# Offset attention and expert dispatch in one block, with a ring of row buffers

**Trace summary.** The page is one execution under the profiler, slowest core; times in us unless marked ns, Lnnn a source line. Parts: engine busy times, 40 slices in busy tenths (PEclk is TensorE's granted clock), DMA queues, the critical chain, the costliest instruction groups (busy, mean ns, idle before and its releaser), DMA issues. The chain is left out here.

```text
span 1535.0 us, 29658 instructions
## 1 busy us (share of the span) xinstructions
PE 1070.5 (70%) x8217; PEld 709.2 (46%) x8217; DVE 906.3 (59%) x2412; ACT 574.5 (37%) x1629; POOL 955.2 (62%) x866
## 2 busy tenths in 40 slices
PE   5438898897631112876653799999999755359996
PEld 4415555555211111554341355555555455348885
DVE  4748888886967894312113678778778343324443
ACT  1329888885100021322111333333332144235553
POOL 4948878874420166777776977768767047725554
PEclk9859999999755555978785999999999855579998
DMA  2221000000620102334336253453343442433331
GB/s 64 50 78 37 1 0 0 0 0 1 159 69 0 7 0 75 71 54 65 56 31 117 48 95 63 79 94 62 79 93 64 80 164 83 140 83 94 98 95 40
DMA packets 160704, 95.58 MB, mean 62 GB/s; under 512 B 100409, under 2 KB 153365, under 8 KB 159492
## 3 DMA queue, kind: packets, MB, share of 16 engines
q1 hardware_dynamic: 141909, 73.26, 21.3%
q0 software_dynamic: 16896, 21.23, 6.8%
q10 hardware_dynamic: 1839, 0.36, 0.1%
HBM read 53.52 MB, written 42.22 MB: 62 GB/s over the span
## 5 line engine op out<-in xcount | busy, mean ns | idle before, releaser
L1937 POOL TENSOR_TENSOR oa_prod_pool<-oa_q,oa_k 128x1680 f32<-128x1680 f32 (+1 forms) x64 | 247.7, 3903 | 83.8 <-ACT oa_q L2154 66.9
L2256 DVE TENSOR_TENSOR oa_prod_dve<-oa_p_q,oa_k 128x1728 f32<-128x1728 f32 (+7 forms) x128 | 151.1, 1224 | 8.7 <-ACT oa_k L2161 8.7
L517 POOL TENSOR_TENSOR at_probs<-at_probs,at_inv_sum 125x500 f32<-125x500 f32 x128 | 127.8, 1019 | 45.0 <-DVE at_inv_sum L797 44.8
L2781 POOL DMA_INDIRECT out_dram<-tp_result,tp_token x80 | 83.1, 1039 | 96.0 <-DVE tp_result L2890 83.8
L1522 POOL DMA_INDIRECT h_rows<-ec_y,ec_rows_out x64 | 102.1, 1596 | 24.3 <-issue 23.0
L1188 POOL TENSOR_TENSOR ch_numbers<-ch_hot_lo,ch_seq_no 125x2048 bf16<-125x2048 bf16 x8 | 42.5, 5315 | 102.7 <-DVE ch_hot_lo L1383 102.7
L2036 PE MATMUL oa_p_zk<-oa_dense,oa_v_ones 125*32 125x125 f32 x1024 | 91.7, 528 | 10.5 <-DMA oa_dense<-diagonals 9.0
L2853 ACT ACTIVATE tp_hidden<-tp_p_hidden,tp_now 128x256 f32<-128x256 f32 x160 | 70.5, 474 | 72.8 <-PE tp_p_hidden L2806 72.8
L717 ACT ACTIVATE at_probs<-at_p_s,at_neg_top 125x125 f32<-125x125 f32 x256 | 91.5, 402 | 0.0
L1613 ACT ACTIVATE ec_hidden<-ec_p_hidden,ec_b_now 128x512 f32<-128x512 f32 x64 | 43.6, 687 | 125.8 <-PE ec_p_hidden L1555 125.6
L714 ACT ACTIVATE at_probs<-at_p_s,at_neg_top 125x125 f32<-125x125 f32 x256 | 72.6, 374 | 42.0 <-DVE at_neg_top L786 41.8
(11 more groups left out here) (352 smaller groups left out, 2628.3 us busy)
## 6 DMA issues: line engine op xcount, KB each, us to landing
tp_rows<-slot_rows SPq DMA_DIRECT2D x40, 258.0 KB, 2.7
oa_dense<-diagonals SPq DMA_DIRECT2D x16, 500.0 KB
diagonals<-oa_probs SPq DMA_DIRECT2D x16, 462.0 KB
oa_dense<-diagonals SPq DMA_DIRECT2D x16, 372.0 KB
experts<-in_m_pack_dram SPq DMA_DIRECT2D x1, 4112.0 KB, 17.3
ec_w<-in_e_w_dram SPq DMA_DIRECT2D x16, 256.0 KB, 3.1
diagonals<-at_zeros SPq DMA_DIRECT2D x2, 1953.1 KB
oa_dense<-diagonals SPq DMA_DIRECT2D x16, 244.0 KB
```

What stands on the lines that cost most here:

```text
L517: pool.tensor_tensor(probs[f][:], probs[f][:], over(inv_sum[:, b, half * HALF:(half + 1) * HALF], L, 2), ALU.mult).then_inc(divided, 1)
L1937: last = pool.tensor_tensor(prod_pool[SLOT[u]][:, a:e, :, lo:L], query_window(q_sb[p], e - a, lo), key_window(p, e - a, first, lo), ALU.mult)
L2256: last = dve.tensor_tensor(prod_dve[SLOT[u]][:, a:e, :, lo:L], query_window(p_q, e - a, lo), key_window(p, e - a, first, lo), ALU.mult)
L2781: pool.indirect_dma_start(out=T.out_rows, out_offset=bass.IndirectOffsetOnAxis(ap=token[a][:, s:s + 1], axis=0), in_=result[a][:, s, :], i ...
```

**Timings so far.**

| | before |
|---|---|
| time, median of 3 | 1537.71 us |
| the profiled execution: time, span | 1536.87 us, 1535.0 us |
| busy in the span: TensorE | 1070.5 us (70%) |
| VectorE | 906.3 us (59%) |
| ScalarE | 574.5 us (37%) |
| GpSimd | 955.2 us (62%) |
| granted TensorE clock, mean | 0.834 |
| granted clock, 1236 to 1360 us | 0.50 |
| GpSimd indirect stores of the dispatch block (L2505) | 64, 972 ns of work each |

**Computes.**

```python
def _L1_attn_ref(x, ...):            # offsets 0..32, 48, 64, 96 (only those below 125 can be valid)
    q, k, v = jnp.split(x @ W_qkv + b_qkv, 3, axis=-1)          # 8 heads of 16
    kg, vg = k[:, :, jc], v[:, :, jc]                            # jc = position - offset
    scores = jnp.einsum('bhnd,bhond->bhon', q, kg * (1 + scale_embed)) / sqrt(16) + bias
    attn = softmax(where(valid, scores, -inf), axis=2)
    out = jnp.einsum('bhon,bhond->bhnd', attn, vg) * if_gain
    return (out_flat * sigmoid(x @ W_gate + b_gate)) @ W_out + b_out

def _L1_ffn_ref(x, ...):
    scores = softmax(x @ Wg + bg)                                # 8 experts
    top_s, top_i = top_k(scores, 1)
    # for each token: relu(x @ W1[e] + b1[e]) @ W2[e] + b2[e] of its own expert e
    return out * top_s

h = h + _L1_attn_ref(_layernorm(h), ...)
h = h + _L1_ffn_ref(_layernorm(h), ...)
```

**Modification.** The two blocks become one. Statistics of finished waves are taken inside the attention loop (waves 0 to 4, one for each two turns; wave 5 in the last turn). After the last group's products the engines take routing steps and attention steps in turn. The rows of all sequences become a ring of four buffers of one wave each; the ring and the expert weights lie where the products were, b2 where the biased scores were, and the routing's PSUM tiles are views of the attention's, partly one where there were two. The expert weights are loaded when the last products are summed. The functions that route, choose and put are otherwise those of before, with the names of their semaphores changed.

```diff
-def stage_offset_attention(T):
+def stage_offset_dispatch(T):
...
+    WB = 2 * GB
+    NW = B // WB
+    RING = 4
+    PROD = 4 * GT
+    PACK = F + F // 128 * D + F // 128
...
+        biased_all = T.sb("oa_biased", [128, NCH * GT])
+        biased = biased_all[:].rearrange("r (c b l) -> r c b l", c=NCH, b=GB)
+        T.expert_b2 = biased_all[:, 0:E * D].rearrange("p (e d) -> p e d", e=E)
+        prods = T.sb("oa_prods", [D, NU * PROD])
+        prod = [prods[:, u * PROD:(u + 1) * PROD].rearrange("d (i b l) -> d i b l", i=4, b=GB) for u in range(NU)]
+        ring_all = prods[:, 0:RING * WB * ROW].rearrange("l (s c) -> l s c", c=ROW)
+        ring = [ring_all[:, i * WB:(i + 1) * WB, :] for i in range(RING)]
+        T.experts = prods[:, RING * WB * ROW:RING * WB * ROW + E * PACK].rearrange("p (e n) -> p e n", e=E)
...
+        f_zT = q_sb
...
+        p_fz = [p_q[:], p_sc[0][:, 0:GT].rearrange("d (b l) -> d b l", b=GB)]
+        p_logits = [p_sc[1][0:L, 2 * WB * E * p:2 * WB * E * (p + 1)].rearrange("l (j b e) -> l j b e", j=2, b=WB)
+                    for p in range(2)]
+        p_place = p_turned[1][0:L, 0:WB * E].rearrange("l (b e) -> l b e", b=WB)
+        p_count = p_turned[0][0:L, 0:E]
...
+            sp.wait_ge(summed, NU * NG)
+            sp.dma_start(T.experts, t["m_pack"]).then_inc(experts_in, 16)
+            sp.wait_ge(turned_made, GB * NG)
+            sp.dma_start(T.expert_b2, t["m_b2"].rearrange("e d -> (e d)").partition_broadcast(128)
+                         .rearrange("p (e d) -> p e d", e=E)).then_inc(experts_in, 16)
+            sp.wait_ge(ends_done, 1)
...
+            def dispatch(w):
+                if w >= RING:
+                    pool.wait_ge(dispatched[w % RING], 16 * WB)
+                    number_tokens(w * WB, slice(w % RING * WB, (w % RING + 1) * WB), WB)
+                pool.wait_ge(h_copied, w + 1)
+                pool.wait_ge(score_done, w + 1)
+                pool.wait_ge(slot_done, w + 1)
+                pool.wait_ge(consts, 11 + max(0, w - RING + 1))
+                for b in range(WB):
+                    pool.indirect_dma_start(out=T.slot_rows,
+                                            out_offset=bass.IndirectOffsetOnAxis(
+                                                ap=slot[:, w * WB + b:w * WB + b + 1], axis=0),
+                                            in_=ring[w % RING][:, b, :], in_offset=None).then_inc(dispatched[w % RING], 16)
...
             with pool.Fori(2, NG // 2 - 1) as k:
                 turn(2 * k, 0)
                 turn(2 * k + 1, 1)
+                final_rstd(k - 2)
             turn(NG - 2, 0)
             turn(NG - 1, 1)
+            final_rstd(NW - 3)
+            pool.wait_ge(summed, NU * (NG - 1) + RING + 1)
+            number_tokens(0, slice(0, RING * WB), RING * WB)
+            pool.wait_ge(padded, 16)
+            for w in range(NW):
+                if w == 2:
+                    final_rstd(NW - 2)
+                if w == 4:
+                    final_rstd(NW - 1)
+                dispatch(w)
...
+            def final_transposes(w):
+                pe.wait_ge(f_z_done, w + 1)
+                if w >= 1:
+                    pe.wait_ge(f_zT_kept, 2 * w)
+                else:
+                    pe.wait_ge(dve_prods, NDVE * NG)
+                    pe.wait_ge(q_kept, NG)
+                    pe.wait_ge(bias_added, NCH * (NG - 1) + 2)
+                for i in range(2):
+                    for b in range(GB):
+                        last = pe.transpose(p_fz[i][:, b, :], ring[w % RING][0:L, i * GB + b, 0:D], T.ident[0:L, 0:L])
+                    last.then_inc(f_zT_made, 1)
...
+            g, even, odd = NG - 1, NG // 2 - 1, NG // 2 - 1
+            final_transposes(0)
+            values_gate(g, 1, 0)
+            turn_scores(g, 0)
+            turn_scores(g, 1)
+            values_gate(g, 1, 1)
+            route(0)
+            turn_scores(g, 2)
+            turn_scores(g, 3)
+            final_transposes(1)
+            places(0)
+            route(1)
+            values(g - 1, 0, even, 0)
+            places(1)
+            gated_transposes(g - 2)
+            turn_sums(g - 1, 0)
+            values(g - 1, 0, even, 1)
+            project_out(g - 2)
+            turn_sums(g - 1, 1)
+            final_transposes(2)
+            route(2)
+            values(g, 1, odd, 0)
+            places(2)
+            gated_transposes(g - 1)
+            turn_sums(g, 0)
+            values(g, 1, odd, 1)
+            project_out(g - 1)
+            turn_sums(g, 1)
+            final_transposes(3)
+            route(3)
+            gated_transposes(g)
+            places(3)
+            project_out(g)
+            for w in range(4, NW):
+                final_transposes(w)
+                route(w)
+                places(w)
...
+            def final_normalize(w):
+                act.wait_ge(f_shift_done, w + 2)
+                if w < RING:
+                    act.wait_ge(summed, NU * (NG - 1) + w + 2)
+                else:
+                    act.wait_ge(dispatched[w % RING], 16 * WB)
+                for b in range(WB):
+                    s = w * WB + b
+                    last = act.activation(ring[w % RING][0:L, b, 0:D], T.H[:, s, :], ACT.Identity,
+                                          bias=f_shift_by[:, s:s + 1], scale=f_rstd[:, s:s + 1])
+                last.then_inc(f_z_done, 1)
...
+            g = NG - 1
+            final_normalize(0)
+            copy_h(0)
+            act.wait_ge(consts, 9)
+            act.wait_ge(summed, NU * (NG - 1) + RING + 1)
+            act.dma_start(ring_all[L:128], over(empty[0:128 - L, :], RING * WB)).then_inc(padded, 16)
+            keep_final_zT(0)
+            keep_vg(g, 1, 0)
+            keep_vg(g, 1, 1)
+            final_normalize(1)
+            exponential(g, 1, 0)
+            exponential(g, 1, 1)
+            exponentials(0)
+            exponential(g, 1, 2)
+            exponential(g, 1, 3)
+            keep_final_zT(1)
+            copy_h(1)
+            final_normalize(2)
+            exponentials(1)
+            keep_raw(g - 1, 0)
+            keep_gatedT(g - 2)
+            keep_raw(g - 1, 1)
+            keep_final_zT(2)
+            copy_h(2)
+            final_normalize(3)
+            exponentials(2)
+            keep_raw(g, 0)
+            keep_gatedT(g - 1)
+            keep_raw(g, 1)
+            keep_final_zT(3)
+            copy_h(3)
+            exponentials(3)
+            keep_gatedT(g)
+            final_normalize(4)
+            for w in range(4, NW):
+                keep_final_zT(w)
+                copy_h(w)
+                if w + 1 < NW:
+                    final_normalize(w + 1)
+                exponentials(w)
...
+            def final_moments(w):
+                T.wait_alone(dve, h_done, 2 * (w + 1))
+                T.wait_alone(dve, f_shift_done, w + 1)
+                for b in range(WB):
+                    dve.bn_stats(f_stats[:, b, :], T.H[:, w * WB + b, :]).then_inc(f_stats_done, 1)
+                T.wait_alone(dve, f_stats_done, WB * (w + 1))
+                for b in range(WB):
+                    dve.bn_aggr(f_mv[:, b, :], f_stats[:, b, :]).then_inc(f_mv_done, 1)
...
+                if final is not None:
+                    final_moments(final)
                 if here(g - 2):
                     divide_and_gate(g - 2, p, 0)
                     divide_and_gate(g - 2, p, 1)
...
             with dve.Fori(2, NG // 2 - 1) as k:
                 turn(2 * k, 0, k)
-                turn(2 * k + 1, 1, k)
-            for g in range(NG - 2, NG + 4):
-                turn(g, g % 2, g // 2)
+                turn(2 * k + 1, 1, k, k - 2)
+            turn(NG - 2, 0, NG // 2 - 1)
+            turn(NG - 1, 1, NG // 2 - 1, NW - 3)
...
+            add_bias(g, 1, 1)
+            add_bias(g, 1, 2)
+            less_maximum(g, 1, 0, NG // 2 - 1)
+            less_maximum(g, 1, 1, NG // 2 - 1)
+            choose(0)
+            less_maximum(g, 1, 2, NG // 2 - 1)
+            less_maximum(g, 1, 3, NG // 2 - 1)
+            score(0)
+            put(0)
+            add_to_h(g - 3)
+            choose(1)
+            score(1)
+            put(1)
+            divide_and_gate(g - 1, 0, 0)
+            divide_and_gate(g - 1, 0, 1)
+            add_to_h(g - 2)
+            final_moments(NW - 2)
+            choose(2)
+            score(2)
+            put(2)
+            divide_and_gate(g, 1, 0)
+            divide_and_gate(g, 1, 1)
+            add_to_h(g - 1)
+            choose(3)
+            score(3)
+            put(3)
+            add_to_h(g)
+            final_moments(NW - 1)
+            for w in range(4, NW):
+                choose(w)
                 score(w)
-                put(w, w % 2)
+                put(w)
...
-          stage_offset_attention, stage_dispatch, stage_top1]
+          stage_offset_dispatch, stage_top1]
...
```

(201 more changed lines are left out.)

305 lines of the change are left out of this document (27 added, 278 removed).

**Effect.** The kernel now needs 3.0% less time.

The changed kernel takes 1490.32 us (median of 4 runs, 1489.27 to 1491.42) against 1537.45 us for the kernel before beside it: ratio 0.9698, 95% interval 0.9686 to 0.9711, or 47.1 us less. The profiled execution took 1489.27 us, with a span of 1487.4 us.

The account below looks back on a forecast made before the run. GpSimd's stores were taken as the bound: start near 1204 us, 81 of stores, some 6 of roots, numbering and waits, 7 of hold-ups, ending near 1298 instead of 1347.7, 50 us earlier: 1488 us, range 1476 to 1504.

Parts of the forecast that it names:

- The stretch of stores: On GpSimd: 64 stores at 1.26 us are 81 us; two roots, the small numbering and waits between waves add some 6.
- What bounds the kernel there: Where the change acts, GpSimd sets the end: 64 indirect stores, each 0.96 us plus 0.30 idle.
- The first store: GpSimd's first indirect store, at 1253.3 us before, was put at about 1204 us, 4 us of it for the loop.
- The cost in the loop: Moments of eight sequences, six times in VectorE's turn in the attention loop: each well under 1 us, 4 us allowed.
- Waits of waves 2 to 4: Wave 2 stands behind the last group's values on TensorE; waves 2 to 4 may hold GpSimd up, 7 us added.
- The ring: The ring of row buffers should not bind, since a buffer is needed again only four waves later.
- The other side: Ring and single buffers let nothing overlap: eight waves of routing and stores in series, 1590 us; chance of slower 0.03.
- The last stage: What follows the stores was to be unchanged, with expert weights loaded beside the stores, well before the end.

**Why the prediction was right.**

The forecast was 1488 us in a range of 1476 to 1504, the measured time is 1490.3. The main cause of the gain is that the first indirect store of the routed rows goes out 22.4 us after the last attention product instead of 65.9, while GpSimd's rate of stores stays the bound until the last one. The mechanism held; that the sum came out within 2.3 us is in part luck, since two errors of 7 us cancel in it. With the stores alone held back until attention had ended, everything else as in the changed kernel, the time was 1523.3 us: 33 of the 47 us gone. With all routing steps placed after attention in the same single block it was 1524.7 us. The stretch of stores also shrank by 5.6 us, as three reciprocal roots left it and four short numberings came in. Point by point:

- **What bounds the kernel there.** The forecast took GpSimd as the bound, 64 stores of 0.96 us with 0.30 us between. Right: in the changed kernel it waits for no slot after its first store, and a repeat of a small reciprocal root before three of the waves made the stretch 8.0 us longer and the kernel 8.7.
- **The first store.** Forecast near 1204 us, measured 1210.7. This was the mis-sized term, by 6.7 us. After the last product TensorE has a backlog (busy for 20.1 of the 22.4 us until the first store) and must end the last group's sums first; the last bias is added at 1198.4, and the transposes of wave 0, which wait for the bias before it, begin at 1198.0. The experts of wave 0 are known at 1205.7, the slots at 1209.8. In between, the counts of wave 0 stand in TensorE's order behind the transposes of wave 1, which waited for ScalarE to normalize that wave. TensorE in order of time:

```profile
1205.96 0.83 PE L2311 MATMUL oa_p_q<-ident,oa_prods 125*128 125x125 f32 x4 [0.72 <-ACT oa_prods L2495]
1206.58 1.04 PE L2311 MATMUL oa_p_sc<-ident,oa_prods 125*128 125x125 f32 x4
1207.81 0.28 PE L2340 MATMUL oa_p_turned<-di_hot,di_earlier 125*125 125x64 bf16 x1 [0.18 <-DVE oa_probs L2613]
```

  So the counts begin 2.2 us after the experts are known. They go to a PSUM tile that is a view of the one from which attention takes its last maxima, and the row names VectorE's subtraction of these maxima as what released them; but TensorE had been idle for only 0.18 us, so the shared tile cost no more than that, and the order of the steps on TensorE and ScalarE cost the rest. Part of it is the clock: TensorE's granted clock was 1.00 (2.4 GHz) until 1206 us, 0.55 from there to 1209 and 0.50 (1.2 GHz) to 1213, though it had been busy for 15.5 of the 17.6 us before it fell, and these transposes took 1.7 us where those of wave 0, at 1.00, took 1.0. How the rest of the 6.7 us divides was not tried.
- **The cost in the loop.** Forecast 4 us for six rounds of statistics, measured 1.7 us over the looped groups (product of group 1 to that of group 15: 318.6 us before, 320.2 after), and 0.9 us later at the last product. Five of the six sets of statistics stand before the last product and keep VectorE busy for 2.3 us each, 11.5 us in all, so idle time took in most of it.
- **Waits of waves 2 to 4.** Forecast 7 us, measured none. Wave 2 did stand behind the values of the last group, but its slots were ready 0.4 us before GpSimd had finished the stores of wave 1. The late first store probably gave it that time, but no run starts the stores earlier, so this is argued and not shown. The two errors cancel: the stores ran from 1210.7 to 1299.6 instead of from 1204 to 1298.
- **The stretch of stores.** Forecast 87 us without waits (81 of stores, 6 for two roots and the numbering), measured 88.8. One detail was miscounted: five roots, not six, stood between the first and last store before.
- **The ring.** Forecast not to bind, since a buffer is wanted again four waves later. Right at a depth of four: ScalarE normalizes wave 4 at 1239.7 with no idle time before it. With only two buffers in use the kernel took 1531.7 us, 41 more, so with them nearly all of the gain is gone. Part of that loss is the order of ScalarE's steps and a late landing beside the weight loads; three buffers were not tried.
- **The other side.** The slow outcome that was weighed, routing and stores of the eight waves in series at 24.5 us a wave, did not occur with four buffers. With two it did in part: four of the seven steps from wave to wave took 17.1 to 17.4 us, the first 30.5, and the two steps where that order of ScalarE does not apply 11.0 and 10.8.
- **The last stage.** Forecast unchanged: 187.3 us from last store to end before, 187.8 after.

**What to carry to other kernels.**

When an engine with a fixed rate of small steps (here one store each 1.26 us) sets the end of a stage, look for the time at which it could begin, and let it begin in the tail of the stage before, even if that tail gets longer: attention ended 11.7 us later here and no store waited for it. What shared that engine's stretch was paid in full (2.7 us for each root that was added), so move such work out. Before cutting buffers, look at the order of steps on each engine: with two buffers ScalarE's wait for a buffer held back exponentials of the previous wave for 25.2 us.

**What was not expected of the hardware.**

Two loads made other transfers land late, though they were issued after most of them. In a kernel with two row buffers the eight stores of wave 0 (132 KB each) were issued from 1213.9 to 1223.9 us, the 4.1 MB and 0.5 MB of expert weights at 1221.8 and 1222.7, and ScalarE, which waited for the last of these stores to land, went on only at 1238.9, 15.0 us after its issue. For the stores of the next wave, with no load beside them, that took 1.7 us, and with the weights loaded 97 us later it took 4.8 us for those of wave 0. The DMA engines were 91% busy from 1213 to 1239 us with the loads, and 46% with the loads later:

```profile
1213.00:1239.00 26.00, 7.33 (x60) 5.89 (x60) 2.06 (x9) 0.31 (x2) 7.86 (x8) 0.57 0.91 283
1213.00:1239.00 26.00, 13.82 (x124) 10.26 (x125) 6.37 (x27) 6.84 (x15) 12.08 (x14) 0.65 0.46 120
```

(the stretch's busy time of TensorE, its weight loads, VectorE, ScalarE and GpSimd, then granted clock, DMA share and GB/s). The Trainium skill, page "DMA: Bandwidth & Descriptors", section "Queues, rings and completion order", states that each DMA engine goes round the queues that have work, a packet at a time. The delay is in line with such sharing, though no run here shows the order of packets. With four buffers no step waits for that landing, and it stays unseen.
